# Both blocks of a batch in one product of the solve, with block-diagonal weights

## The diff under test

The two kinds of products become one. The inverse is copied out twice, once for each block with the other block's rows scaled by zero (`block_s`), so that 64 rows of `tx` hold a block-diagonal weight; a new tile `left` holds the operands of batch f in the first 32 rows and of batch f - 2 in the second 32 rows, and GpSimd copies them there (`first_blocks`, `corrections`, `keep_solutions`). All ten passes run both t stages and all three s stages. The correction of the first block is read from the s stages, in three parts.

```diff
-        av = sb("av", [128, 2, N2 + K, NSY])
+        a2 = sb("a2", [128, 2, NSY, N2])
+        v2 = sb("v2", [128, 2, NSY, K])
+        left = sb("left", [128, NSY, LW])
...
 # TensorE
-                        for b2 in range(2):
-                            row = TP * b2
-                            last = mm(o[row:row + SLOT, m // 12, col:col + T_X], tx[row:row + SLOT, n, T_X:TW],
-                                      av[row:row + SLOT, f % 2, :, n], at_tile=(row, row))
-                    if second:
-                        for n in range(2 * m, 2 * m + 2):
-                            for b2 in range(2):
-                                row = TP * b2 + SLOT
-                                last = mm(o[row:row + SLOT, n // 24, K * (n % 24):K * (n % 24 + 1)],
-                                          tx[row:row + SLOT, n, T_X:TW], wv2[row:row + SLOT, f % 2, n, :], at_tile=(row, row))
+                for m in range(24):
+                    n = 24 * l + m
+                    col = T_OUT * (m % 12)
+                    for b2 in range(2):
+                        rows = slice(TP * b2, TP * (b2 + 1))
+                        last = mm(o[rows, m // 12, col:col + T_OUT].rearrange("p (e j) -> p e j", e=2), tx[rows, n, T_X:TW],
+                                  right_sides(f, rows, n), at_tile=(TP * b2, TP * b2))
...
-                        for b2 in range(2):
-                            row = TP * b2
-                            last = mm(o[row + SLOT:row + SLOT + N2, m // 8, col:col + SW],
-                                      av[row:row + SLOT, f % 2, 0:N2, n], tx[row:row + SLOT, n, 0:SW], at_tile=(row, row + SLOT))
-                    if second:
-                        for n in range(3 * m, 3 * m + 3):
-                            for b2 in range(2):
-                                row = TP * b2 + SLOT
-                                last = mm(o[TP * b2:TP * b2 + SLOT, n // 24, K * (n % 24):K * (n % 24 + 1)],
-                                          tat[row:row + SLOT, f % 2, n, :], pv[row:row + SLOT, n, :], at_tile=(row, TP * b2))
+                    for b2 in range(2):
+                        rows = slice(TP * b2, TP * (b2 + 1))
+                        last = mm(o[rows, m // 8, col:col + SW], left[rows, n, 0:2 * SLOT],
+                                  tx[rows, n, 0:SW], at_tile=(TP * b2, TP * b2))
...
 # ScalarE
-                a(tx[:, :, T_X:T_X + N2].rearrange("p (l n) j -> p l n j", l=2),
-                  hpair(key)[:, :, 0:24 * N2].rearrange("p l (n j) -> p l n j", j=N2), ACT.Copy, scale=token_s[:, :]
-                  ).then_inc(x_ready, 1)
+                if DELAY <= f < NC:
+                    rows = (slice(0, 128),)
+                else:
+                    first = 0 if f < NC else SLOT
+                    rows = (slice(first, first + SLOT), slice(TP + first, TP + first + SLOT))
+                for e in range(2):
+                    for x in rows:
+                        last = a(tx[x, :, T_X + SLOT * e:T_X + SLOT * e + N2].rearrange("p (l n) j -> p l n j", l=2),
+                                 hpair(key)[x, :, 0:24 * N2].rearrange("p l (n j) -> p l n j", j=N2), ACT.Copy,
+                                 scale=block_s[x, e:e + 1])
+                last.then_inc(x_ready, 1)
...
 # GpSimd
+                    for b2 in range(2):
+                        rows = slice(TP * b2 + SLOT, TP * (b2 + 1))
+                        last = nc.gpsimd.tensor_copy(pv[rows, :, :], tx[rows, :, T_V:T_X])
+                    last.then_inc(pv2_ready, 1)
...
+                for b2 in range(2):
+                    last = nc.gpsimd.tensor_copy(left[first_rows(b2), :, L_R + K * (c % 2):L_R + K * (c % 2 + 1)],
+                                                 v2[first_rows(b2), c % 2])
+                last.then_inc(v1_ready, 1)
...
+                for b2 in range(2):
+                    last = nc.gpsimd.tensor_copy(left[first_rows(b2), :, L_A:L_A + N2], a2[first_rows(b2), c % 2])
+                last.then_inc(a12_ready, 1)
...
+                for b2 in range(2):
+                    rows = slice(TP * b2 + SLOT, TP * (b2 + 1))
+                    last = nc.gpsimd.tensor_copy(left[rows, :, 0:N1], tat[rows, f % 2])
+                last.then_inc(correction_ready, 1)
...
 # VectorE
-                              tv[rows, f % 2].rearrange("p (l n) k -> p l (n k)", l=2), hpair(key)[rows, :, 0:24 * K],
-                              ALU.subtract)
+                    last = tt(pv[rows, n, :].rearrange("p (b n) k -> p b n k", b=2),
+                              tv[rows, f % 2, n, :].rearrange("p (b n) k -> p b n k", b=2),
+                              hpair(key)[rows, :, 0:8 * SW].rearrange("p b (n j) -> p b n j", j=SW)[:, :, :, T_V:T_X], ALU.subtract)
```

More of the change, by code:

```diff
@@ L77 @@
 S_AT, U_AT = 0, 2 * SC * SLOT
-O_AT = U_AT + 2 * N2 * SLOT
+O_AT = U_AT
 OW = (N2 - 1) * N2
-SUO = O_AT + 2 * OW
+SUO = U_AT + 2 * N2 * SLOT
 FS = 6 * (N2 - 1) + 7
@@ L85 @@
 GC = 3
-T_A, T_V, T_X, TW = 0, N2, N2 + K, N2 + K + SLOT
+T_V, T_X, TW = N2, N2 + K, N2 + K + 2 * SLOT
+T_OUT = 2 * N2
 SW = T_X + N1
+L_A, L_R, LW = SLOT, 2 * SLOT, 2 * SLOT + K + N2
 V_TOKB, V_CLS, V_MAA, V_TD, V_LNW, V_LNB, V_PAR, V_LUC, V_POS = 0, 2, 4, 16, 18, 20, 22, 24, 26
@@ L315, in add_t @@
         def add_t(f, l):
[L316 to L320, removed]
+            ringh.add(("t", f, l), (t_ready, 2 * f + l + 1))
         def add_s(f, j):
             frees = [(w_ready, 3 * f + j + 1), (tat_ready, 3 * f + j + 1)] if f < NC else []
[L324 to L327, removed]
+            if f >= DELAY:
+                frees.append((pv1_ready, 3 * (f - DELAY) + j + 1))
+            ringh.add(("s", f, j), *frees)
         def add_y(f, half):
@@ L799, in inverse, with right_sides @@
                     for row in slots_of(f):
-                        last = mm(o[row:row + N2, n // 24, col:col + N2], gm_v[row:row + SLOT, 0, :, n],
-                                  gm_v[row:row + SLOT, 1, :, n], at_tile=(row, row))
+                        last = mm(o[row:row + SLOT, n // 24, col:col + N2], gm[row:row + SLOT, 0:SLOT, n],
+                                  gm[row:row + SLOT, N2:2 * N2, n], at_tile=(row, row))
                 if part == 5:
                     last.then_inc(ringh_made, 1)
[L805 to L809, removed]
+            def right_sides(f, rows, n):
+                x = left[rows, n, L_A:L_A + 1]
+                return bass.AP(x.tensor, x.offset, [list(x.ap[0]), [L_R - L_A + K * (f % 2), 2], [1, N2]])
@@ L810, in first_products @@
+            def first_products(f, l):
                 key = ("t", f, l)
-                if part == 0:
+                if l == 0:
                     pe.wait_ge(x_ready, f + 1)
-                    if first:
-                        pe.wait_ge(gram_clipped, GC * (f + 1))
-                        pe.wait_ge(v_ready, 2 * f + 2)
-                    if second:
+                    if f < NC:
+                        pe.wait_ge(a12_ready, f + 1)
+                        pe.wait_ge(v1_ready, f + 1)
+                    if f >= DELAY:
@@ L817, in first_products @@
                         pe.wait_ge(w_ready, 3 * (f - DELAY + 1))
-                    wait_free(pe, ringh, key)
+                wait_free(pe, ringh, key)
                 o = hpair(key)
[L820 to L823, removed]
-                        for b2 in range(2):
-                            row = TP * b2
-                            last = mm(o[row:row + SLOT, m // 12, col:col + T_X], tx[row:row + SLOT, n, T_X:TW],
-                                      av[row:row + SLOT, f % 2, :, n], at_tile=(row, row))
-                    if second:
-                        for n in range(2 * m, 2 * m + 2):
-                            for b2 in range(2):
-                                row = TP * b2 + SLOT
-                                last = mm(o[row:row + SLOT, n // 24, K * (n % 24):K * (n % 24 + 1)],
-                                          tx[row:row + SLOT, n, T_X:TW], wv2[row:row + SLOT, f % 2, n, :], at_tile=(row, row))
@@ L834, in first_products @@
[L834 to L842, removed]
-                key = ("s", f, j)
[L844 to L850, removed]
-                o = hpair(key)
[L852 to L855, removed]
-                        for b2 in range(2):
-                            row = TP * b2
-                            last = mm(o[row + SLOT:row + SLOT + N2, m // 8, col:col + SW],
-                                      av[row:row + SLOT, f % 2, 0:N2, n], tx[row:row + SLOT, n, 0:SW], at_tile=(row, row + SLOT))
-                    if second:
-                        for n in range(3 * m, 3 * m + 3):
-                            for b2 in range(2):
-                                row = TP * b2 + SLOT
-                                last = mm(o[TP * b2:TP * b2 + SLOT, n // 24, K * (n % 24):K * (n % 24 + 1)],
-                                          tat[row:row + SLOT, f % 2, n, :], pv[row:row + SLOT, n, :], at_tile=(row, TP * b2))
```

(143 more changed lines are left out.)

85 lines of the change are left out of this document (35 added, 50 removed).

## The computation

```python
gram = jnp.einsum('bhtk,bhsk->bhts', kn, kn)
temp = jax.nn.softplus(lucid_temp)
P = jnp.eye(Tt) + jnp.exp(jnp.clip(temp * gram, -20.0, 20.0))   # 37 x 37 for each image and head
Pv = jnp.linalg.solve(P, v_h)
y = jnp.einsum('bhts,bhsk->bhtk', A, Pv)
```

## Baseline

| | before |
|---|---|
| time, median of 3 | 893.57 us |
| the profiled execution | 894.65 us, span 892.7 us |
| PE busy | 740.4 us (83%), 14786 matmuls |
| PEld busy | 560.1 us (63%) |
| DVE busy | 584.0 us (65%) |
| ACT busy | 318.5 us (36%) |
| POOL busy | 39.0 us (4%), 42 instructions |
| mean granted TensorE clock | 0.803 |

### Profiler output for the unedited kernel

The page is one execution under the profiler, slowest core; times in us unless marked ns, Lnnn a source line. Parts: engine busy times, 40 slices in busy tenths (PEclk is TensorE's granted clock), DMA queues, the critical chain, the costliest instruction groups (busy, mean ns, idle before and its releaser), DMA issues.

```text
span 892.7 us, 33062 instructions
## 1 busy us (share of the span) xinstructions
PE 740.4 (83%) x14786; PEld 560.1 (63%) x14786; DVE 584.0 (65%) x1719; ACT 318.5 (36%) x608; POOL 39.0 (4%) x42
## 2 busy tenths in 40 slices
PE   5998859999998798888689858777787789988977
PEld 3665546786866576676576646455665667767755
DVE  4564695997978965966787495744275537867220
ACT  2455526427436326324431621250233113212232
POOL 7000000000000000000000000000000000000000
PEclk9997968869869788767766756888699868869699
DMA  7130201101101102101400221030020003002010
GB/s 269 51 117 38 92 1 52 53 3 62 44 12 52 45 3 74 44 4 21 148 4 2 66 73 34 9 95 13 4 73 20 24 3 90 15 22 74 17 38 11
DMA packets 29526, 41.87 MB, mean 47 GB/s; under 512 B 15925, under 2 KB 25439, under 8 KB 29256
## 3 DMA queue, kind: packets, MB, share of 16 engines
q1 hardware_dynamic: 29384, 39.75, 14.3%
HBM read 25.18 MB, written 14.55 MB: 45 GB/s over the span
## 4 chain that ended last, share of the span: by engine, by line
PE 62%; DVE 20%; issue 9%; ACT 5%; DMA 2%; SPq 1%; DVEq 0%; ACTq 0%
PE bank L618 33%; PE bank L619 29%; DVE suo L1730 3%; DVE suo L1738 3%; ACT din_m L1246 1%; DVE din_m L1782 1%; DVE gm L1765 1%; DMA yin<-y_spill 1%; DVE at L1694 1%; DVE prod L1607 1%; ACT av L1247 1%; DVE rdiag L1723 1%; DVE xs L1626 1%; DVE wv L1784 1%; ACT L1458 1%
## 5 line engine op out<-in xcount | busy, mean ns | idle before, releaser
L1730 DVE SCALAR_TENSOR_TENSOR suo<-suo,rdiag 128x342 f32<-128x342 f32 (+5 forms) x360 | 131.9, 408 | 0.4
L1738 DVE TENSOR_TENSOR suo<-suo 128x342 f32<-128x342 f32 (+5 forms) x360 | 108.6, 342 | 0.0
L619 PE MATMUL bank<-gm 32*19 32x19 f32 x3072 | 47.7, 205 | 31.7 <-issue 23.2
L619 PE MATMUL bank<-tx,av 32*19 32x53 f32 x1536 | 62.8, 239 | 7.2 <-issue 5.2
L619 PEld LDWEIGHTS bank<-gm 32*19 32x19 f32 x3072 | 45.4, 134 | 35.7 <-issue 27.3
L618 PE MATMUL bank<-hn,wfc_s 128*128 128x296 f32 x192 | 62.2, 484 | 5.4 <-DVE hn L1884 5.4
L618 PE MATMUL bank<-xs,wproj_s 128*128 128x296 f32 (+1 forms) x144 | 45.6, 474 | 17.1 <-DVE xs L1626 16.6
L619 PEld LDWEIGHTS bank<-tx,av 32*19 32x19 f32 x1536 | 50.1, 118 | 12.3 <-issue 12.0
L618 PE MATMUL bank<-wpr_s,hact 128*128 128x192 f32 (+1 forms) x288 | 54.1, 339 | 3.6 <-ACT hact L1337 2.2
L618 PEld LDWEIGHTS bank<-hn,wfc_s 128*128 128x128 f32 x192 | 42.5, 226 | 22.2 <-issue 7.3
L1607 DVE SCALAR_TENSOR_TENSOR prod<-bank,chan_s,dx 128x296 f32<-128x296 f32 x80 | 32.2, 443 | 36.4 <-PE bank L619 36.4
(11 more groups left out here) (184 smaller groups left out, 1397.4 us busy)
## 6 DMA issues: line engine op xcount, KB each, us to landing
at_spill<-at SPq DMA_DIRECT2D x8, 888.0 KB, 5.1
atc<-at_spill SPq DMA_DIRECT2D x8, 888.0 KB, 5.7
pat<-in_patches SPq DMA_DIRECT2D x8, 864.0 KB, 4.9
h_spill<-hbuf SPq DMA_DIRECT2D x8, 222.0 KB, 4.7
gate_spill<-th SPq DMA_DIRECT2D x8, 222.0 KB, 2.3
y_spill<-yT SPq DMA_DIRECT2D x8, 222.0 KB, 2.6
out<-osb SPq DMA_DIRECT2D x16, 96.0 KB
wproj_s<-in_wkvrg SPq DMA_DIRECT2D x1, 1152.0 KB, 8.6
```

The source lines that it names most:

```text
L619: return nc.tensor.matmul(o, l, r, start=start, stop=stop, tile_position=at_tile)
L1730: stt(out=o_m[:, l, 0:N2 * k].rearrange("p (c i) -> p c i", i=k), in0=s_m[:, l, N2 + k, 0:k].unsqueeze(1).broadcast_to([128, N2, k]), scal ...
L1738: tt(rest, rest, o_m[:, l, 0:N2 * k].rearrange("p (c i) -> p c i", i=k), ALU.subtract).then_inc(fstep, 1)
```

## A guess before measuring

The tensor engine was taken to set the pace (62% of the chain its work, 9% issue). 31 us saved, less 7 for two batches and 4 for the inverse's copy, gave 20 us: 873 us, range 848 to 892.

## Measured

Run time went down by 3.2%.

The changed kernel takes 862.26 us, median of four runs (857.58 to 866.04), against 891.96 us for the kernel before in the same comparison (883.54 to 895.24). The ratio is 0.9678, with a 95% interval of 0.9588 to 0.9769: 3.2% faster, about 29 us. The ratios are taken over runs in the chip's faster state alone, the medians over all runs, so a ratio need not be the quotient of two medians. The profiled execution took 857.58 us with a span of 855.8 us, the fastest of the four, and that of the kernel before 894.65 us, near the upper end of its runs; so the two traces lie 36.9 us apart, somewhat more than the medians.

A forecast was written before the change was run, and what follows sets the result against it.

The forecast's parts named there:

- The price of the narrow products: Second block's 16-column products, six batches: dropping them saves 2.9 us in the first stage, 4.5 in the next, 44 in all.
- Of these 44 us 71% reach the end: Of the tensor time removed, the chain's 71% of tensor work and issue comes off the end: 31 us.
- The two late passes that now run the wide products: Two batches with only narrow products now run all 384 wide ones, 6.3 + 4.8 us for about 7.4: 7 us added.
- Four us for the second copy of the inverse, nothing for GpSimd: The inverse's copy, 1.05 us, runs twice, mostly covered: 4 us charged; GpSimd's copies have nearly a whole batch of slack.
- The way to a slower kernel: 64-row tiles with doubled weights run half as slow again: ten batches pay 5.6 us each, ending near 905 us; slower 0.13.
- the rival of the main cause: Follow-up rival: turning `av` alone shortens ScalarE's copies and saves 15 to 30 us, to 862-877 us; no chance given.

## Looking back

### Why the prediction was right, and where its sizes were off

I had forecast 873 us, 20 us below the time before, with a range of 848 to 892. The kernel took 862.26 us against 891.96, a ratio of 0.9678 (0.9588 to 0.9769). The direction and the mechanism were right. **The main cause is the 16-column products of the second block that left TensorE's path**: with nothing else done than leaving them out of the six passes of the solve that hold both blocks (all but 20 of 384 records in each), the kernel before took 861.82 us (ratio 0.9582, 0.9476 to 0.9689), and with the same number of products added behind the wide ones the changed kernel took 916.17 us (ratio 1.0214, 1.008 to 1.0347). That the forecast of 20 us came as near as it did to the 29 us measured is in part luck, since two errors of opposite sign stand in the sum.

- *The price of the narrow products: 2.9 and 4.5 us in the two stages that held them (the first t and the first s stage), 44 us over six passes.* The number held: in the batch that it was read from, the two stages went from 6.13 and 6.13 us to 2.93 and 1.98, 7.35 us less, and with these products left out of the kernel before the six passes were 42.5 us shorter. Two things in it were not seen. The 4.5 us set a stage at a granted clock of 0.50 (1.2 GHz) against plain products at 1.00 (2.4 GHz), so it is not the products' work alone; and the batch was a dear one, for in the first of the six passes the two stages took 5.04 and 5.73 us. Added again behind the wide products, at a clock of 0.91 and 1.00, they made the two stages 3.6 and 3.1 us longer, so their price is near the forecast without the low clock too. The merged products run about as fast as the plain ones did: 96 in 2.93 us, 31 ns each, where 33 was assumed, and 64 in 1.98 us, 31 ns each, where 25 was assumed.
- *Of these 44 us 71% reach the end, 31 us, as the chain's share of TensorE and issue.* Too low for the changed kernel, and the term that was sized wrong. With GpSimd's copies cut, the changed kernel lay 47 us (39 to 55) below the kernel before, with the late passes and the second copy of the inverse already paid. In the traces the six passes fell by 52.7 us, more than the products themselves. For the missing products alone the times do not settle it: 37 us (28 to 47), which holds 31, against 42.5 us in the traces. Nor did all of it come off everywhere: the six passes gained 8.0, 14.3, 4.9, 3.4, 10.1 and 12.0 us, and in the fourth TensorE then waited 8.6 us at one place for VectorE, 3.2 before. The chain's share over the whole span is an average and could not tell these passes apart.
- *Not foreseen: the clock.* In the kernel before, the granted clock in the six passes was 0.67 to 0.83 of 2.4 GHz, after the change 0.79 to 0.95. Six projection products that came right behind a stage with narrow products took 2.34 us at 0.50, and 1.27 us at 1.00 after the change. But the narrow products alone do not decide it: with them left out, the projections behind the first t stage still took 2.28 us in the same batch, and with them added again behind the wide ones those behind the first t stage took 2.34 us and those behind the first s stage 1.27. Why the merged form keeps the higher clock stays open. That the clock explains all of the 10 us by which the changed passes are shorter than those with the products merely left out is argued from these rows, not shown.
- *The two late passes that now run the wide products: 7 us more.* Over-sized: the lengths of these passes, 19.60 and 17.85 us, became 20.13 and 20.15, 2.8 us more together.
- *Four us for the second copy of the inverse, nothing for GpSimd, whose copies have a batch of slack.* This step failed. No wait of TensorE for GpSimd's copies shows in the trace, but while they ran, VectorE's elimination steps, which read two SBUF tiles, slowed down: one pair took 1.30 us for 0.57, and the two elimination lines grew from 240.5 to 266.4 us in all. With the copies cut to one system of 48, the lines went back to 245.6 us and the time from 862.26 to 842.89 us (ratio 0.9471, 0.9381 to 0.9561). So the copies cost about 18 us, and VectorE's share of the chain rose from 20% to 35%. In the traces 14.5 us of this came off ahead of the six passes and 9.4 us in the seven stretches between them. What the second copy of the inverse costs by itself no run shows.
- *What I passed over:* the inverse's weights grew from 19 to 32 columns, 21 us of busy time. With 19 columns put back, the time was 854.15 us (ratio 0.9598, 0.9522 to 0.9673): the idle time ahead of them took 7.5 of the 21 us, and the rest cannot be told from the noise in the whole time. In the traces the stretches between the passes, where the inverse is formed, had grown by 16.5 us with the change, and with 19 columns they were 13.7 us shorter. So that growth is not GpSimd's alone, and how it divides between the copies and the weights stays open.
- *The way to a slower kernel: 64-row tiles half as slow again, near 905 us.* It did not come about, as the 31 ns show, though the products of the second kind did slow by a quarter. Its 905 us is 893.57 plus 56 less 44; with the 71% and the 7 and 4 us of the main sum it would have been 913.
- *The layout, the rival of the main cause:* turning the operand tile alone, so that a system's columns lie side by side, gave a ratio of 0.9951 (0.9902 to 0.9999), half a per cent at the most likely.

The errors had opposite signs. In the traces the passes gained 22 us more than I had let through, and the stretches between them lost 12 us more than I had charged.

### What to carry to other kernels

Price the removed work by the stage that it stands in, and look there at which wait ends last: the chain's share over the whole span does not say how much of it comes off, which was 3.4 us in one pass here and 14.3 in another. Read the granted clock beside each stage before setting two of them against each other. A helper engine that is off the path and in time is not free: look for what reads the same memory while it runs, here VectorE's steps with two SBUF inputs. Products of different tile sizes belong in blocks of one size, not in turns (1007.15 us in turns here, 916.17 in blocks).

### What the runs showed of the hardware

- *Alternating tile sizes.* 288 records of 64-row and 32-row products took 15.59 us in turns and 6.57 us as two blocks, and the kernel 1007.15 us for 916.17. The clock was low too during the former (0.52 over 300 to 313.5 us, against 0.91 over the latter), so the rows do not say how much of it is the change of size alone.
- *Many small products and their gaps.* In the inverse, blocks of 128 records are followed by issue gaps. In the batch below, the period of a block hardly moved when its busy time did. The timelines of before and after, PE:

```profile
444.29 1.64 PE L619 MATMUL bank<-gm 32*19 32x19 f32 x128 [2.28 <-issue]
448.03 1.08 PE L619 MATMUL bank<-gm 32*19 32x19 f32 x74 [2.09 <-issue]
```

```profile
423.35 2.33 PE L621 MATMUL bank<-gm 32*32 32x19 f32 x128 [1.40 <-issue]
427.08 1.40 PE L621 MATMUL bank<-gm 32*32 32x19 f32 x71 [1.40 <-issue]
```

  From one block's start to the next it was 3.74 us before and 3.73 after. 128 matmuls and 128 weight loads make 256 instructions, and the instruction queue moved 99 packets after the change for 117 before: 18 fewer for 4,608 TensorE instructions fewer, 256 for each. So a count of instructions, not only of columns, seems to set the pace there. Over the whole kernel it does not set it alone: busy and idle time of the inverse's products together were 79.4 us before, 91.4 after, and 77.9 with 19 columns put back, where the period of such a block was 3.46 us. The Trainium skill, "Runtime: NRT & Kernel Launch", section "Instruction fetch mechanics", says that instructions come in blocks of 256 and that the cost of crossing from one block to the next is mostly hidden; the block size agrees with the packets above, the gaps of 1.4 to 2.3 us do not look hidden. That they are this fetch is argued, not shown.
